# Delta-rule scan: two state buffers in turn, both products of the old state on GpSimd, the query's row sums on VectorE

**Profiler page.** One profiled execution on the slowest core, in us unless ns is written; L12 is line 12 of the kernel. 1 busy time (PEld: TensorE's weight loads), 2 busy tenths in 40 slices (PEclk: granted clock), 3 DMA queues, 4 the chain that ended last, 5 costly groups with the idle time before them and its releaser, 6 DMA issues.

```text
span 4724.5 us, 67499 instructions
## 1 busy us (share of the span) xinstructions
PE 3970.4 (84%) x23076; PEld 3095.3 (66%) x23076; DVE 3490.1 (74%) x6414; ACT 2147.9 (45%) x4922; POOL 123.1 (3%) x85
## 2 busy tenths in 40 slices
PE   4337999999989798887979879797988979888797
PEld 1115777777768576766867667586766757676675
DVE  8993222222238988888898898988889898898885
ACT  2222444444445454454545545454444545455452
POOL 0000000000000000000000000000000000000000
PEclk7668999999987887778777786877778777787777
DMA  2000000000000000000000000000000000000001
GB/s 64 0 0 18 0 0 0 0 0 0 0 18 1 1 1 1 1 1 1 1 1 1 1 2 1 1 1 1 1 1 1 1 1 1 1 1 1 1 1 36
DMA packets 13719, 20.08 MB, mean 4 GB/s; under 512 B 920, under 2 KB 10816, under 8 KB 12864
## 3 DMA queue, kind: packets, MB, share of 16 engines
q1 hardware_dynamic: 13376, 15.91, 1.1%
HBM read 11.72 MB, written 4.19 MB: 3 GB/s over the span
## 4 chain that ended last, share of the span: by engine, by line
issue 41%; PE 38%; DVE 18%; ACT 2%; POOL 2%; DVEq 0%; DMA 0%; POOLq 0%; SPq 0%; ACTq 0%
PE PB L557 10%; PE PB L489 6%; PE PB L516 6%; PE PB L500 5%; DVE NSC L783 3%; PE PB L512 3%; PE PB L482 3%; DVE SC L764 2%; DVE SC L803 2%; DVE SC L795 2%; PE PB L485 1%; DVE SC L780 1%; PE PB L576 1%; DVE RX L834 1%; POOL SM L325 1%
## 5 line engine op out<-in xcount | busy, mean ns | idle before, releaser
L557 PE MATMUL PB<-SC,CST 128*128 128x128 f32 x4096 | 750.2, 359 | 78.1 <-DVE SC L764 78.1
L557 PEld LDWEIGHTS PB<-SC,CST 128*128 128x128 f32 x4096 | 709.1, 268 | 135.6 <-issue 74.3
L1332 DVE SCALAR_TENSOR_TENSOR X<-PB,GATE,X 128x128 f32 (+1 forms) x512 | 144.2, 345 | 628.2 <-PE PB L1123 628.2
L1017 ACT ACTIVATE HT<-PB,CST 128x512 f32<-128x512 f32 x512 | 347.1, 689 | 498.9 <-PE PB L1088 497.2
L1123 PEld LDWEIGHTS PB<-W,HT 128*128 128x128 f32 x4096 | 478.9, 194 | 40.6 <-issue 38.3
L355 ACT ACTIVATE W<-PB,NM 128x128 f32<-128x128 f32 (+1 forms) x1024 | 418.0, 422 | 159.7 <-DVE NM L809 159.4
L365 ACT ACTIVATE W<-PB 128x512 f32<-128x512 f32 x384 | 229.9, 603 | 562.3 <-PE PB L516 328.9
L1123 PE MATMUL PB<-W,HT 128*128 128x128 f32 x4096 | 483.6, 278 | 0.0
L1088 PE MATMUL PB<-SC,W 128*128 128x512 f32 x1024 | 461.4, 596 | 0.0
L447 ACT ACTIVATE SC<-SC 128x512 f32<-128x512 f32 x512 | 301.3, 629 | 285.2 <-DVE SC L795 285.2
L576 PE MATMUL PB<-W,HT 128*128 128x128 f32 x2048 | 297.7, 307 | 113.0 <-DVE RX L834 98.5
(11 more groups left out here) (261 smaller groups left out, 5900.9 us busy)
## 6 DMA issues: line engine op xcount, KB each, us to landing
W<-in_W SPq DMA_DIRECT2D x2, 2048.0 KB
out<-X SPq DMA_DIRECT2D x16, 256.0 KB, 2.3
W<-in_W1b SPq DMA_DIRECT2D x1, 1024.0 KB
W<-in_W2b SPq DMA_DIRECT2D x1, 1024.0 KB
X<-in_x SPq DMA_DIRECT2D x1, 512.0 KB, 4.6
WC<-in_WC SPq DMA_DIRECT2D x1, 264.0 KB
WA<-in_WA SPq DMA_DIRECT2D x1, 256.0 KB, 2.6
CST<-in_CST SPq DMA_DIRECT2D x1, 234.5 KB, 2.9
```

Source lines behind the costliest of these rows:

```text
L557: last = nc.tensor.matmul(PB[7][:, (k % 2) * P:(k % 2 + 1) * P].rearrange("p (i l) -> p i l", l=4), ident, pq[:, :, 4 * m:4 * m + 4], star ...
L1017: nc.scalar.activation(HT[:, e % 2, c * TOK:(c + 1) * TOK], PB[c][:, :], ACT.Relu, bias=CST[:, C_B1 + k:C_B1 + k + 1]).then_inc(sig["b_h"], 1)
```

**Timings so far.**

| what | before |
|---|---|
| runs, median | 4715.32 us |
| profiled execution, its span | 4724.5 us |
| busy: TensorE / VectorE / ScalarE / GpSimd | 3970.4 / 3490.1 / 2147.9 / 123.1 us |
| VectorE busy in the loop over units, by slices of the span | 80 to 90% |
| start of a unit's power on GpSimd (L325), first to last of 16 | 1406.2 to 4473.1 us |

**Computes.**

```python
x = x + _L0_attn_ref(xn, ...) + _L0_ffn_ref(xn, ...)
xn = _layernorm(x, axis=-1)
x = x + _L1_attn_ref(xn, ...) + _L1_ffn_ref(xn, ...)

def step(S, inp):                    # in _L1_attn_ref; the reference takes b from the shape of x
    logits_t, k_t, v_t, beta_t, q_t = inp
    ...                              # uw: the weights of the two best blocks, sm: softmax of all four
    kn = k_t / (jnp.linalg.norm(k_t, axis=-1, keepdims=True) + 1e-06)
    retrieved = jnp.einsum('bnij,bnj->bni', S, kn)
    delta = v_t - retrieved
    outer = delta[..., :, None] * kn[..., None, :]
    S_upd = jnp.tanh(beta_t[..., None] * S + outer)
    w = uw[..., None, None]
    S_new = (1.0 - w) * S + w * S_upd
    Sq = jnp.einsum('bnij,bj->bni', S_new, q_t)
    block_out = Sq * (Sq * jax.nn.sigmoid(Sq))
    out_t = jnp.einsum('bn,bnd->bd', sm, block_out)
    return (S_new, out_t)
```

**Modification.** The state alternates between two buffers, old and new. GpSimd makes the decayed state (`BS`) and, one step late, the query's product (`PQ`), both from the buffer that holds the old state; a query's product waits until VectorE has reduced the one before. VectorE reduces each query's product from SBUF in one instruction, in slot 1 of the step after; the fold on TensorE and the reductions of pairs are gone. ScalarE writes (1 - w) times the old state into the other buffer ahead of the tanh; the tanh is taken in place and is no longer scaled on ScalarE, since the blend on VectorE multiplies it by w.

```diff
@@ cell_pool
+            def products(u, k):
+                pool.wait_ge(sig["sq_reduced"], 1 + u * STEPS + k)
+                nc.gpsimd.tensor_tensor(v3(PQ), v3(STATE[(k + 1) % 2]), bi(QQ[:, k, :]),
+                                        ALU.mult).then_inc(sig["sq_product"], 1)
...
-                pool.wait_ge(sig["h_var"], u + 1)
-                rstd_pow(RSTD[:, :], VE[:, :], TILES, sig["h_rstd"])
+                for st in range(STEPS):
+                    if st == 0:
+                        pool.wait_ge(sig["p_beta"], u + 1)
+                    pool.wait_ge(sig["s_ready"], 2 + 2 * (u * STEPS + st))
+                    nc.gpsimd.tensor_tensor(v3(BS), v3(STATE[st % 2]), bj(BT[:, st, :]),
+                                            ALU.mult).then_inc(sig["beta_s"], 1)
+                    if st >= 1:
+                        products(u, st - 1)
+                    if st == 10:
+                        pool.wait_ge(sig["h_var"], u + 1)
+                        rstd_pow(RSTD[:, :], VE[:, :], TILES, sig["h_rstd"])
+                pool.wait_ge(sig["s_ready"], 2 + 2 * (u * STEPS + STEPS))
+                products(u, STEPS - 1)
@@ cell_act
+            def keep_state(u, st):
+                if st == 0:
+                    act.wait_ge(sig["w_known"], u + 1)
+                act.wait_ge(sig["s_ready"], 2 + 2 * (u * STEPS + st))
+                act.wait_ge(sig["sq_product"], 1 + u * STEPS + st)
+                nc.scalar.activation(STATE[(st + 1) % 2], STATE[st % 2], ACT.Copy,
+                                     scale=SM16[:, 6, st:st + 1]).then_inc(sig["kept"], 1)
...
                 for st in range(STEPS):
+                    keep_state(u, st)
                     before_tanh(u, st)
                     for h in range(2):
                         act.wait_ge(sig["z_ready"], 2 * (u * STEPS + st) + h + 1)
-                        nc.scalar.activation(rows(TH, h), rows(ZB, h), ACT.Tanh).then_inc(sig["th_done"], 1)
-                    for h in range(2):
-                        act.wait_ge(sig["th_done"], 2 * (u * STEPS + st) + h + 1)
-                        nc.scalar.activation(rows(TH, h), rows(TH, h), ACT.Copy,
-                                             scale=SM16[:, 4, st:st + 1]).then_inc(sig["w_ready"], 1)
+                        nc.scalar.activation(rows(ZB, h), rows(ZB, h), ACT.Tanh).then_inc(sig["th_done"], 1)
@@ cell_pe: sum_products and its calls are gone
-                    last = nc.tensor.matmul(PB[7][:, (k % 2) * P:(k % 2 + 1) * P].rearrange("p (i l) -> p i l", l=4),
-                                            ident, pq[:, :, 4 * m:4 * m + 4], start=(m == 0), stop=(m == NS // 4 - 1))
@@ cell_dve
-            def products(u, k):
-                dve.wait_ge(sig["sq_summed"], 1 + u * STEPS + k)
-                V.tensor_tensor(v3(PQ), v3(St), bi(QQ[:, k, :]), ALU.mult).then_inc(sig["sq_product"], 1)
-            def reduce_pair(u, k):
...
+            def reduce_products(u, k):
+                dve.wait_ge(sig["sq_product"], 2 + u * STEPS + k + 1)
+                V.tensor_reduce(SQ[:, k, :], v3(PQ), AX, ALU.add).then_inc(sig["sq_reduced"], 1)
...
-                m = ch.mark(V.tensor_tensor(v3(PRD), v3(St), bi(KN[:, st, :]), ALU.mult))
-                ch.done(V.tensor_tensor(v3(BS), v3(St), bj(BT[:, st, :]), ALU.mult))
+                dve.wait_ge(sig["s_ready"], 2 + 2 * (u * STEPS + st))
+                state, after = STATE[st % 2], STATE[(st + 1) % 2]
+                m = ch.mark(V.tensor_tensor(v3(PRD), v3(state), bi(KN[:, st, :]), ALU.mult))
...
+                dve.wait_ge(sig["beta_s"], u * STEPS + st + 1)
                 for h in range(2):
                     V.tensor_tensor(rows(ZB, h), rows(ZB, h), rows(BS, h), ALU.add).then_inc(sig["z_ready"], 1)
-                if st >= 1:
-                    products(u, st - 1)
                 beside(4)
-                if st >= 1:
-                    dve.wait_ge(sig["sq_product"], u * STEPS + st)
+                dve.wait_ge(sig["kept"], u * STEPS + st + 1)
                 for h in range(2):
-                    dve.wait_ge(sig["w_ready"], 2 * (u * STEPS + st) + h + 1)
-                    ch.updated = ch.mark(V.scalar_tensor_tensor(rows(St, h), rows(St, h), SM16[:, 6, st:st + 1],
-                                                                rows(TH, h), ALU.mult, ALU.add))
+                    dve.wait_ge(sig["th_done"], 2 * (u * STEPS + st) + h + 1)
+                    V.scalar_tensor_tensor(rows(after, h), rows(ZB, h), SM16[:, 4, st:st + 1], rows(after, h),
+                                           ALU.mult, ALU.add).then_inc(sig["s_ready"], 1)
...
-                    if st >= 3 and st % 2 == 1 and slot == (2 if st <= 8 else 3):
-                        reduce_pair(u, st - 2).then_inc(sig["sq_reduced"], 1)
+                    if st >= 2 and slot == 1:
+                        reduce_products(u, st - 2)
```

More of the change, by code:

```diff
@@ L43 @@
 C_END = C_EPS + 1
-PER_CELL = 167
+PER_CELL = 118
 CELL_SEMS = (
-    "scaled", "p_proj", "p_copied", "p_b", "p_bt", "p_ss", "p_norm", "p_lc", "p_le", "vq_copied", "p_beta",
-    "z_ready", "th_done", "w_ready", "sq_product", "sq_summed", "sq_reduced", "sq_ready", "sq_t", "bo_ready", "co_ready", "co_copied",
+    "scaled", "s_ready", "w_known", "beta_s", "kept", "p_proj", "p_copied", "p_b", "p_bt", "p_ss", "p_norm", "p_lc", "p_le", "vq_copied", "p_beta",
+    "z_ready", "th_done", "sq_product", "sq_reduced", "sq_t", "bo_ready", "co_ready", "co_copied",
     "f_var", "f_rstd", "f_xn", "f_tr", "f_xa", "f_q", "f_k", "f_v", "f_vt",
@@ L270, in top_two @@
                                     ALU.mult).then_inc(signal, 1)
-        St = SC[:, 0:1024]
-        PRD, ZB, BS, TH, PQ = (SC[:, k * 1024:(k + 1) * 1024] for k in range(1, 6))
+        STATE = (SC[:, 0:1024], SC[:, 1024:2048])
+        PRD, ZB, BS, PQ = (SC[:, k * 1024:(k + 1) * 1024] for k in range(2, 6))
         CU = QM[:, 0, :].rearrange("p (s b) -> p s b", b=B)
@@ L322, in cell_pool @@
         def cell_pool(pool):
+            def products(u, k):
+                pool.wait_ge(sig["sq_reduced"], 1 + u * STEPS + k)
+                nc.gpsimd.tensor_tensor(v3(PQ), v3(STATE[(k + 1) % 2]), bi(QQ[:, k, :]),
+                                        ALU.mult).then_inc(sig["sq_product"], 1)
+            pool.wait_ge(sig["scaled"], 1)
             with pool.Fori(0, UNITS) as u:
@@ L446, in cell_act @@
                         act.wait_ge(sig["z_ready"], 2 * (u * STEPS + st) + h + 1)
-                        nc.scalar.activation(rows(TH, h), rows(ZB, h), ACT.Tanh).then_inc(sig["th_done"], 1)
-                    for h in range(2):
-                        act.wait_ge(sig["th_done"], 2 * (u * STEPS + st) + h + 1)
-                        nc.scalar.activation(rows(TH, h), rows(TH, h), ACT.Copy,
-                                             scale=SM16[:, 4, st:st + 1]).then_inc(sig["w_ready"], 1)
+                        nc.scalar.activation(rows(ZB, h), rows(ZB, h), ACT.Tanh).then_inc(sig["th_done"], 1)
                     after_tanh(u, st)
-                act.wait_ge(sig["sq_ready"], u + 1)
+                act.wait_ge(sig["sq_reduced"], 1 + (u + 1) * STEPS)
                 nc.scalar.activation(TB[:, :], SQ[:, :, :].rearrange("p s i -> p (s i)"), ACT.Tanh,
@@ L546, in project_cell @@
                     last.then_inc(sig["p_proj"], 1)
[L548 to L556, removed]
-                    last = nc.tensor.matmul(PB[7][:, (k % 2) * P:(k % 2 + 1) * P].rearrange("p (i l) -> p i l", l=4),
-                                            ident, pq[:, :, 4 * m:4 * m + 4], start=(m == 0), stop=(m == NS // 4 - 1))
-                last.then_inc(sig["sq_summed"], 1)
             def hidden(u, e):
@@ L606, in cell_pe @@
                             project_attention(u, 0)
-                        if j == 2:
-                            sum_products(u, c)
                         transposes(u, c, j)
@@ L622, in cell_pe @@
                 project_attention(u, 1)
-                sum_products(u, 8)
                 project_cell(u + 1, (2, 3))
                 project_cell(u + 1, (4, 5, 6, 7))
-                sum_products(u, 9)
                 pe.wait_ge(sig["h_xn"], u + 1)
@@ L640, in cell_pe @@
                     e = 2 * (st - 11)
-                    sum_products(u, st - 1)
                     expert_out(u, e)
@@ L647, in cell_pe @@
                         hidden(u, e + 3)
-                sum_products(u, 14)
-                sum_products(u, 15)
                 pe.wait_ge(sig["bo_ready"], u + 1)
@@ L671, in cell_dve @@
             dve.wait_ge(sig["g_rstd"], 1)
-            V.memset(St, 0.0).then_inc(sig["scaled"], 1)
+            dve.sem_inc(sig["s_ready"], 2)
+            dve.sem_inc(sig["sq_product"], 2)
+            V.memset(STATE[0], 0.0).then_inc(sig["scaled"], 1)
             dve.wait_ge(sig["scaled"], 1)
@@ L756, in prep @@
                 ch.reach(m)
-                ch.done(V.tensor_scalar(SM16[:, 6, :], SM16[:, 4, :], -1.0, 1.0, ALU.mult, ALU.add))
```

(31 more changed lines are left out.)

**Forecast.** The prediction took VectorE, waiting mainly for TensorE, to set the pace in the loop over units. From 4715 us it took 370 and 160, giving 4185, and added 410 for exclusion: 4595 us, range 4260 to 4890.

**Outcome.** Change in run time: +10.8%.

The kernel after takes 5225.9 us, median of four runs (5223.67 to 5227.18), beside 4716.05 us for the kernel before (4709.27 to 4740.36): 1.1076 times as long, 95% interval 1.1044 to 1.1108.

What follows compares the result with a forecast made beforehand.

Steps and rivals of the forecast that it cites:

- The fold is a burden on TensorE, and 160 us of VectorE's waiting come back.: TensorE's queue: the fold, 722.7 us, stands ahead of the attention's transposes; without it 160 of 235.5 us idle are regained.
- VectorE sets the pace, and its 370 us lie all on the path.: Loop over units: VectorE is busy most of every scan step; the change takes 370 us off it over 256 steps.
- The forecast of 4185 us with free products on GpSimd: Whole kernel, if GpSimd's products cost nothing: 4715 - 370 - 160 = 4185 us.
- Exclusion between VectorE and GpSimd costs 1.6 us a step, 410 us.: Scan steps: VectorE's operations on two SBUF tensors may stand still while a GpSimd product reads; charged 410 us.
- Two products of 2 to 3 us fit into a step.: GpSimd in each scan step: two multiplies of 2 to 3 us each fit into over 10 us.
- The way to the slower side, 4870 us,: Each step: exclusion exposes twice 1.22 us on VectorE, 625 us; only 100 us idle return; near 4870 us; chance 40%.

**Why the prediction was wrong.**

It forecast a gain of 120 us; the kernel lost 510. The main cause is one for which the sum had no term: without the fold, the eight 128 x 128 matmuls a step that summed the query's product, TensorE was granted 1.2 GHz throughout the attention's steps (0 to 8 of a unit's 16), and these steps wait for TensorE. The missing fold took 347 us (in the profiles 22.2 us a unit, 18.3 of them in those steps). The second cause, of like size, is that VectorE's instructions stand still behind GpSimd's products (291 us); and the rest of the change, above all the relief of VectorE, was worth only 128 us.

Each of the three terms comes from a pair of runs, and is uncertain by some 20 us. The rest of the change gave 128 us: 4716.05 us before, 4588.0 with the new kernel's fold put back for nobody to read and its GpSimd products cut to 1 of 32 rows. Full products on GpSimd took 291 (4879.4 with the unread fold and full products). The missing fold took 347 (5225.9). -128 + 291 + 347 = 510. Taken in the other order, the products cost 326 us and the fold 312, so which of the two is the larger is open.

**"The fold is a burden on TensorE, and 160 us of VectorE's waiting come back."** This step failed, and the sum put at nothing what came in its place. With the fold gone the granted clock of the attention's steps was 0.50, 1.2 GHz, without a break; with it, 0.66 to 0.74 by unit in the kernel before. The same scores' matmul took 646 ns for 452, TensorE was busy for 109 of the 115 us of eight such steps, and an attention step became 16.27 us long, with full products on GpSimd and with cut ones alike. None of the 160 us came back: VectorE idled 409.5 us before the maxima of scores, where these and the reductions of the folds had made it idle 252.0. Two runs show that it is the fold: matmuls as many and as large, read by nobody, put the clock at 0.74 and took 347 us off the new kernel; and seven eighths of the fold removed from the kernel before, with nothing else touched, put the clock at 0.50 and made that kernel 277 us slower. The Trainium skill (TensorE: Matmul & The Clock Gate, Part 1) says that a gate sets TensorE's clock by how busy it has lately been; the runs agree in that less work brought the lower level.

**"VectorE sets the pace, and its 370 us lie all on the path."** Wrong in the attention's steps. With the products on GpSimd cut, so that VectorE did not stall, and with the fold's matmuls put back, steps 0 to 8 took 109.0 us a unit, and 109.3 before: what VectorE no longer did there it spent waiting, 316.6 us before the maxima of two heads against 146.1. Only the other steps gained, 6.3 us in steps 9 to 14 and 1.7 in the rest of a unit, which times 16 is 128 us again. The profile before had the sign: in steps 1 to 8 of a unit TensorE was busy for 97.57 of 97.90 us and VectorE for 84.15, and what shortens VectorE's work there only lengthens its waits. The forecast of 4185 us with free products on GpSimd had both errors in it: with the products cut and no fold the kernel took 4899.6.

**"Exclusion between VectorE and GpSimd costs 1.6 us a step, 410 us."** The mechanism was right and the charge not far off. Per step the outer product grew by 1.27 us (2.49 for 1.22), delta by 0.60, the key's product by 0.21: 2.08 us, or 533 over 256 steps, and a run with the products cut to 1 of 32 rows has all three at their old lengths. On the time it is 291 to 326 us: the attention's steps wait for TensorE in any case, and their length differs by less than 2 us a unit between full and cut products. The place was as feared: the reduction that releases the query's product on GpSimd is followed by delta and the outer product, and in one of the 160 steps in which the outer product was the one held, the product started 0.06 us ahead of it, and it took 3.37 us; in 80 others delta was held. The Trainium skill (SBUF — State Buffer, Who interferes with whom) has a VectorE instruction with two SBUF inputs and a GpSimd one that reads SBUF exclude each other for the whole instruction, the later one waiting. The trace agrees: the outer product ended 1.08 us after the product did, not much less than its own 1.22; and the reduction of the key's product, with one SBUF input, took 1.22 us in each of the 203 steps in which it started while GpSimd made the decayed state.

**"Two products of 2 to 3 us fit into a step."** Right: 2.35 us for the query's product, and 2.74 for the decayed state with its wait behind the key's product (1.91 where it did not wait). GpSimd was idle most of the time.

**The way to the slower side, 4870 us,** held the exclusion and less idle time regained. With the products at full length and the clock kept up the kernel took 4879.4, but that the numbers meet is luck: the way reckoned 470 us gained and 625 lost, the runs show 128 and 291. What carried the measured time out of the range is the clock, which had no place in the sum.

**What to carry to other kernels.**

Before work is taken off TensorE, look at its granted clock in the stretch: where it goes up and down between its levels, matmuls that look like a burden may be what keeps it up, and the price of the rest has to be reckoned at both levels. Work moved to GpSimd ran here not beside VectorE's instructions on two SBUF tensors but in turn with them, so what counts is which of those follow right behind its release. And a saving counts only in stretches where its engine is not already waiting for another.

**What the hardware showed that was not expected.**

- TensorE stayed at a granted clock of 0.50 through attention stretches of 114 to 117 us in which the records have it busy for 94 to 98% (109.0 of 115.3, 109.7 of 114.4, 114.7 of 116.5 us); with the fold's 8 small matmuls a step among the same work it was 0.66 to 0.77, by unit.
- An instruction of VectorE with a single SBUF tensor was held too: the first scaling of the normalised rows (128 x 128, a subtraction and a multiply by scalars) took 1.93 us at 3057.82 us of the kernel after, where GpSimd's decayed state ran from 3057.75 for 1.91 us; the next one of its kind took 0.34. The Trainium skill (SBUF — State Buffer, Who interferes with whom) names such an instruction among those that can take the path shared with GpSimd, and the trace agrees. In order of time:

```profile
3057.75 1.91 POOL L340 TENSOR_TENSOR SC<-SC,HT 128x1024 f32<-128x1024 f32 x1
3057.82 1.93 DVE L732 TENSOR_SCALAR XNT<-RX,MV,RSTD 128x128 f32 x1 [0.32 <-POOL RSTD L232]
...
3059.80 0.34 DVE L732 TENSOR_SCALAR XNT<-RX,MV,RSTD 128x128 f32 x1
```

- The same GpSimd multiply of 1024 elements takes 1.91 us at its shortest where the second operand is one value for each row of 32 (the decayed state) and 2.35 us where it is one row for all (the query's product).
